# Batch-norm statistics and a per-tile normalisation on ScalarE ahead of the one-hot pass of a two-layer graph network

### Which function is being tuned?

```python
def _layernorm(x, axis=-1, eps=1e-05):
    m = jnp.mean(x, axis=axis, keepdims=True)
    v = jnp.var(x, axis=axis, keepdims=True)
    return (x - m) / jnp.sqrt(v + eps)

h = jnp.maximum(_layernorm(x, axis=-1), 0.0)
msg_sum = segment_sum(h[src], dst)            # first layer: mean over the edges of a target
h1 = relu(batchnorm(msg_sum / max(deg, 1) @ Wl.T + bl + h @ Wr.T))
x = x + h1
h = jnp.maximum(_layernorm(x, axis=-1), 0.0)
# second layer, twice: segment_max(h[src] @ W_msg + edge_attr @ W_edge, dst) + h @ W_root + b
x = x + second_layer(h)
```

### What was edited?

1. x's first block of 20 tiles is loaded ahead of the targets (`dst_a`).
2. The statistics are taken by 100 batch-norm instructions (`bn_stats`), one for each tile, and five short operations for each block of 20 tiles (`variance`). Centring, the squares and the two reductions are gone.
3. The normalisation and the Relu are one ScalarE activation for each tile, with `rstd` as scale and `shift` as bias, for the first four blocks of 20 tiles (`ACT_BLOCKS`); for the fifth, VectorE does it with one `tensor_scalar` for each tile. GpSimd's scaling is gone.
4. GpSimd's second rest writes the low part as bf16 into `Hs` itself; ScalarE's copy of the low part is gone.
5. The steps for x are put at other places in VectorE's and ScalarE's lists, among the work on the targets; the last first rests stand behind the first members of the one-hot pass.

```diff
-            sp.dma_start(dst_a, dst.rearrange("(p j) -> p j", p=FP_)).then_inc(s_dsta, 16)
             for n in range(XB):
                 at = slice(n * XT, (n + 1) * XT)
                 node_dma(sp, X[:, at, :], x_v[:, at, :], s_xblock[n])
+                if n == 0:
+                    sp.dma_start(dst_a, dst.rearrange("(p j) -> p j", p=FP_)).then_inc(s_dsta, 16)
...
@@ GpSimd
-            for n in range(LB + 3):
-                if n < LB:
-                    at = slice(n * LT, (n + 1) * LT)
-                    pool.wait_ge(s_norm, n + 1)
-                    pool.tensor_tensor(X[:, at, :], X[:, at, :],
-                                       rstd[:, at].unsqueeze(2).to_broadcast([NP, LT, D]), ALU.mult) \
-                        .then_inc(s_scaled, 1)
-                if n >= 3:
-                    at = slice((n - 3) * LT, (n - 2) * LT)
-                    pool.wait_ge(s_mid, n - 2)
-                    pool.tensor_tensor(X[:, at, :], X[:, at, :], Hs[:, at, D:2 * D], ALU.subtract).then_inc(s_r2, 1)
+            for n in range(LB):
+                at = slice(n * LT, (n + 1) * LT)
+                pool.wait_ge(s_mid, n + 1)
+                pool.tensor_tensor(Hs[:, at, 2 * D:3 * D], X[:, at, :], Hs[:, at, D:2 * D], ALU.subtract) \
+                    .then_inc(s_low, 1)
...
@@ ScalarE
-            act.wait_ge(s_dst, 16)
-            act.wait_ge(s_fread, 1)
-            nc.scalar.copy(dst_f, dst_i).then_inc(s_dstf, 1)
-            for n in range(LB + 4):
-                (square, root, high, middle and low part of the lots n to n - 4)
+            def mid_part(n):
+                at = slice(n * LT, (n + 1) * LT)
+                act.wait_ge(s_r1, n + 1)
+                nc.scalar.copy(Hs[:, at, D:2 * D], X[:, at, :]).then_inc(s_mid, 1)
+
+            for n in range(XB):
+                at = slice(n * XT, (n + 1) * XT)
+                act.wait_ge(s_var, n + 1)
+                nc.scalar.activation(ln_a[:, at], ln_b[:, at], ACT.Sqrt, scale=1.0 / D,
+                                     bias=eps[0:NP, :]).then_inc(s_std, 1)
+                if n < ACT_BLOCKS:
+                    act.wait_ge(s_norm, n + 1)
+                    for t in range(n * XT, (n + 1) * XT):
+                        nc.scalar.activation(X[:, t, :], X[:, t, :], ACT.Relu, bias=shift[:, t:t + 1],
+                                             scale=rstd[:, t:t + 1]).then_inc(s_scaled, 1)
+                act.wait_ge(s_scaled, (n + 1) * XT)
+                for m in range(n * XT // LT, (n + 1) * XT // LT):
+                    at = slice(m * LT, (m + 1) * LT)
+                    nc.scalar.activation(Hs[:, at, 0:D], X[:, at, :], ACT.Relu).then_inc(s_hi, 1)
+                if n == 2:
+                    act.wait_ge(s_dst, 16)
+                    act.wait_ge(s_fread, 1)
+                    nc.scalar.copy(dst_f, dst_i).then_inc(s_dstf, 1)
+                if n >= 2:
+                    for m in range((n - 2) * XT // LT, (n - 1) * XT // LT):
+                        mid_part(m)
+                if n == 3:
+                    convert(0, -1, 0)
+                    convert(1, -1, 1)
+            for m in range(LB - 2 * (XT // LT), LB):
+                mid_part(m)
...
@@ VectorE
+            def block_stats(n):
+                at = slice(n * XT, (n + 1) * XT)
+                dve.wait_ge(s_xblock[n], 32)
+                for t in range(n * XT, (n + 1) * XT):
+                    nc.vector.bn_stats(stats[:, t, :], X[:, t, :]).then_inc(s_tst, 1)
+                dve.wait_ge(s_tst, (n + 1) * XT)
+                variance(at)
+
+            def block_scale(n):
+                scale_and_shift(slice(n * XT, (n + 1) * XT), n + 1)
+
+            def scale_tiles(n):
+                dve.wait_ge(s_norm, n + 1)
+                for t in range(n * XT, (n + 1) * XT):
+                    ts(X[:, t, :], X[:, t, :], rstd[:, t:t + 1], shift[:, t:t + 1], ALU.mult, ALU.add) \
+                        .then_inc(s_scaled, 1)
+
+            def first_rest(n):
+                at = slice(n * LT, (n + 1) * LT)
+                dve.wait_ge(s_hi, n + 1)
+                stt(out=X[:, at, :], in0=X[:, at, :], scalar=0.0, in1=Hs[:, at, 0:D], op0=ALU.max,
+                    op1=ALU.subtract).then_inc(s_r1, 1)
...
             link(ts(ramp_t[:, :], ramp_p[:, 0:2 * TILES], -0.5 * TILES - 0.5, None, ALU.add))
+            block_stats(0)
             dve.wait_ge(s_dsta, 16)
...
                 tt(first_oh[b], ...).then_inc(s_foh, 1)
-            centre(0)
+            block_scale(0)
+            block_stats(1)
...
             dve.sem_inc(s_tabs, 1)
+            block_scale(1)
             dve.wait_ge(s_tabT, 1)
...
             chunk_index(1, 1)
+            block_stats(2)
+            first_rest(0)
+            block_scale(2)
+            first_rest(1)
+            block_stats(3)
+            first_rest(2)
+            block_scale(3)
+            first_rest(3)
+            block_stats(4)
             dve.wait_ge(s_dstf, 1)
...
             ts(diag[:, :], ident[:, :], spans[:, 0:1], None, ALU.mult).then_inc(s_diag, 1)
-            for n in range(1, LB + 3):
-                (centre(n), sum of squares, reciprocal and first rest of the lots n to n - 3)
-            dve.wait_ge(s_norm, LB)
-            link(tt(shift[:, :], ln_c[:, :], rstd[:, :], ALU.mult))
+            block_scale(4)
+            scale_tiles(4)
...
+            first_rest(4)
+            first_rest(5)
             members(0, -1, 0)
+            first_rest(6)
             split(0, 0)
+            for n in range(7, LB):
+                first_rest(n)
             dve.wait_ge(s_noded, 16)
             blocks(dve, sparse)
```

More of the change, by code:

```diff
@@ L69 @@
 XB = 5
+ACT_BLOCKS = 4
 EPS = 1e-5
@@ L271, in gnn_kernel @@
         s_same = sem("s_same")
-        s_cen = sem("s_cen")
-        s_sq = sem("s_sq")
         s_var = sem("s_var")
@@ L282, in gnn_kernel @@
         s_low = sem("s_low")
-        s_sq2 = sem("s_sq2")
+        s_tst = sem("s_tst")
         s_dsta = sem("s_dsta")
@@ L784, in evacuate @@
                     nc.scalar.copy(total[odd][:, :], total_ps).then_inc(s_tcopy, 1)
-            convert(0, -1, 0)
-            convert(1, -1, 1)
             blocks(act, evacuate)
@@ L814, in split_messages @@
                         at = slice((n - 2) * LT, (n - 1) * LT)
-                        act.wait_ge(s_r2, LB * k + n - 1)
+                        act.wait_ge(s_r2, LB * (k - 1) + n - 1)
                         nc.scalar.copy(ml_parts[:, at, 1, :], sq[n % 2]).then_inc(s_low, 1)
@@ L873, in _ @@
             groups(act, store_x, batch_norm)
-            act.wait_ge(s_var, LB + 1)
+            act.wait_ge(s_var, XB + 1)
             nc.scalar.activation(ln_a[:, :], ln_b[:, :], ACT.Sqrt, scale=1.0 / D,
                                  bias=eps[0:NP, :]).then_inc(s_std, 1)
-            act.wait_ge(s_norm, LB + 1)
+            act.wait_ge(s_norm, XB + 1)
             def second_norm(g, s, i):
@@ L1118, in scale_and_shift @@
                     op1=ALU.mult).then_inc(s_norm, 1)
-            def centre(n):
-                at = slice(n * LT, (n + 1) * LT)
[L1123 to L1127, removed]
+            def block_stats(n):
[13 more added lines that the diff above has]
+            def first_rest(n):
+                at = slice(n * LT, (n + 1) * LT)
+                dve.wait_ge(s_hi, n + 1)
+                stt(out=X[:, at, :], in0=X[:, at, :], scalar=0.0, in1=Hs[:, at, 0:D], op0=ALU.max,
+                    op1=ALU.subtract).then_inc(s_r1, 1)
             dve.wait_ge(s_const, CONSTS)
@@ L1460, in _ @@
             variance(slice(0, TILES))
-            scale_and_shift(slice(0, TILES), LB + 1)
+            scale_and_shift(slice(0, TILES), XB + 1)
             def copy_transposed(g, s, i):
```

### What did one profiled run look like?

How to read it: one execution, slowest core, us unless ns; L and a number is a source line. 1 busy time by engine, 2 the same in 40 slices (tenths; PEclk the granted TensorE clock), 3 DMA queues, 4 the chain that set the end, 5 groups by cost and what they waited for, 6 DMA issues and landing times.

```text
span 10436.6 us, 244793 instructions
## 1 busy us (share of the span) xinstructions
PE 8887.7 (85%) x62027; PEld 5980.2 (57%) x62027; DVE 6918.7 (66%) x15519; ACT 2020.0 (19%) x3206; POOL 6575.9 (63%) x6345
## 2 busy tenths in 40 slices
PE   4999999997778888888888887788888888888882
PEld 4999999996544444444444444544444454444441
DVE  7999999995465655565565565465565566556554
ACT  5777777774400000000000000100000000000000
POOL 3333333331077777777777777777777777777777
PEclk9999999998589999999999998699999999999996
DMA  1000000001033333333333333333333333333333
GB/s 39 12 13 12 12 13 13 12 13 44 19 95 100 101 100 102 100 101 101 100 99 101 100 102 93 80 101 99 100 101 99 102 100 100 102 100 99 101 100 81
DMA packets 536030, 798.53 MB, mean 77 GB/s; under 512 B 232971, under 2 KB 365009, under 8 KB 535585
## 3 DMA queue, kind: packets, MB, share of 16 engines
q0 software_dynamic: 201920, 313.12, 15.1%
q10 hardware_dynamic: 91808, 310.46, 7.7%
q1 hardware_dynamic: 242234, 174.20, 6.4%
HBM read 470.75 MB, written 327.92 MB: 77 GB/s over the span
## 4 chain that ended last, share of the span: by engine, by line
POOL 52%; PE 25%; issue 19%; DVE 2%; DMA 1%; ACT 0%; POOLq 0%; DVEq 0%; SPq 0%; ACTq 0%
POOL lower L693 52%; PE psum L956 15%; PE psum L947 7%; PE psum L916 1%; PE psum L910 1%; DMA lower<-states,lidx 1%; PE psum L1000 0%; DMA arena<-in_dst 0%; POOL lower L702 0%; PE psum L1001 0%; PE psum L964 0%; PE psum L963 0%; POOLq L691 0%; DVE XA L1126 0%; DVE lower L1243 0%
## 5 line engine op out<-in xcount | busy, mean ns | idle before, releaser
L693 POOL DMA_INDIRECT lower<-table,idx x5736 | 5502.6, 959 | 2136.0 <-issue 1765.9
L1048 PE MATMUL psum<-arena,work 125*128 125x384 bf16 x19200 | 3577.0, 353 | 968.1 <-DVE work L1342 968.1
L1048 PEld LDWEIGHTS psum<-arena,work 125*128 125x128 bf16 x19200 | 1994.8, 105 | 2609.4 <-DVE work L1342 1109.1
L1372 DVE TENSOR_TENSOR lower<-lower,psum 128x384 f32<-128x384 f32 x1564 | 771.1, 547 | 2527.8 <-DMA lower<-table 1471.4
L1380 DVE SCALAR_TENSOR_TENSOR lower<-lower,mask 128x96 f32<-128x96 f32 x5728 | 1838.0, 321 | 204.1
L792 ACT ACTIVATE mask<-same 128x12 f32 (+1 forms) x522 | 70.8, 206 | 7126.0 <-DVE carry L1384 7068.7
L682 POOL DMA_INDIRECT sums_dram<-total,sidx x123 | 304.1, 2472 | 1460.2 <-ACT total L784 1445.9
L1243 DVE TENSOR_TENSOR lower<-ramp_p,arena 128x4096 bf16<-128x4096 bf16 x492 | 1126.0, 2289 | 62.7 <-PE psum L947 41.8
L1029 PE MATMUL psum<-We,lower 128*128 128x384 f32 x3124 | 1089.5, 492 | 90.9 <-DVE lower L1372 82.1
L947 PE MATMUL psum<-lower 128*128 128x100 bf16 x15744 | 1051.5, 208 | 11.8 <-DVE lower L1243 8.9
L947 PEld LDWEIGHTS psum<-lower 128*128 128x128 bf16 x15744 | 935.3, 98 | 83.5 <-issue 5.5
(11 more groups left out here) (220 smaller groups left out, 4931.4 us busy)
## 6 DMA issues: line engine op xcount, KB each, us to landing
states<-lower ACTq DMA_DIRECT2D x520, 576.0 KB
lower<-table SPq DMA_DIRECT2D x8320, 0.4 KB
lower<-table ACTq DMA_DIRECT2D x8320, 0.4 KB
lower<-in_ea_main SPq DMA_DIRECT2D x520, 192.0 KB
lower<-table,idx POOLq DMA_INDIRECT x5736
srcbc<-in_src_pe SPq DMA_DIRECT2D x384, 62.5 KB
XA<-in_x SPq DMA_DIRECT2D x10, 840.0 KB
idx<-in_src SPq DMA_DIRECT2D x520, 6.0 KB
```

The lines of the kernel that those rows point to most:

```text
L693: pool.indirect_dma_start(out=gbuf[b][:, n, :], out_offset=None, in_=table[:, :], in_offset=bass.IndirectOffsetOnAxis(ap=idx[b][:, n:n + 1 ...
L1048: last = nc.tensor.matmul(to, one_hot[e][j][:, r, :], of, start=g == 0 and m == 0, stop=g == PG - 1 and m == 2)
L1372: tt(rows, rows, bank[b % 2 * QG + q][:, 0:n * D], ALU.add).then_inc(s_qadd[k], 1)
```

### How long did it take before?

| what | value |
|---|---|
| time before, median of 3 runs | 10441.72 us (10441.51 to 10447.34) |
| the profiled execution's time | 10438.37 us |
| its span | 10436.6 us |
| mean granted TensorE clock of the span | 0.917 |
| VectorE busy, 54 to 136 us | 64.58 of 82 us |
| ScalarE busy, 54 to 136 us | 42.53 of 82 us |
| GpSimd busy, 54 to 136 us | 48.55 of 82 us |
| TensorE busy, 54 to 136 us | 0.47 of 82 us |
| TensorE busy, 136 to 2400 us (one-hot pass) | 2255.96 of 2264 us |

### Faster or slower?

New time over old: 0.9987, so close to no change.

The changed kernel takes 10427.03 us (median of 20 runs, 10421.61 to 10433.41) against 10441.34 us for the kernel before (20 runs beside them): ratio 0.9987, 95% interval 0.9981 to 0.9992. It is 14.3 us faster, 0.13%; the interval reaches from 8 to 20 us. The forecast was 10414 us, 27.7 us under the time before.

The account below looks back on a forecast made before the run. TensorE was taken as saturated from the first one-hots, ScalarE as the new bound ahead of them. ScalarE's root at about 89 us plus VectorE's tail gave one-hots at 105 us, 28 us earlier: 10414 us, 8 in 10 between 10398 and 10431.

Parts of the forecast that it names:

- one for one behind the start: From the first one-hot on, TensorE is saturated; what the stage ahead saves, 28 us, should reach the end in full.
- ScalarE's chain: Ahead of the one-hots: four blocks at 7.6 us of activations plus 2.0 us of high parts, fifth block's root about 89 us.
- The tail on VectorE: From the fifth block's root to the first one-hots: VectorE's remaining work, from about 89 us to 105 us.
- 1 to 2 us for sharing with GpSimd: Allowance on VectorE, before the first one-hots, for running beside GpSimd: 1 to 2 us.
- twenty scalings: VectorE's 20 scalings after the fifth block's root, put at 3.5 us by estimate.
- six first rests: VectorE's six first rests ahead of the one-hots, at 1.27 us each, 7.6 us in all.
- last low parts: The last low part follows the first one-hots, at 108 to 111 us; block 0 of the one-hot pass absorbs it.
- way to the other side: ScalarE and VectorE wait on each other, rests take 2 us or more, TensorE's clock falls earlier: 10455 us; no separate chance.
- The load order: At the stage's beginning: targets queue behind x's first block, costing 4 us by estimate; the block's statistics hide in the wait.
- Nothing is given back behind the start: After the first one-hots, the whole saving of 28 us was to reach the end, with no later loss.

Follow-up runs that it names:

- the second pair: Second traces: the changed kernel run again unedited, ratio 0.9986 to the kernel before; the kernel before run again unedited, 10441.86 us.
- the two edited kernels before: The kernel before without GpSimd's scaling and second rest on x, 10421.47 us; the kernel before with 84 memsets and 46 copies added, 10460.82 us.

### Why was the prediction right in its direction and nearly twice too large?

The time before was 10441.3 us, the time after 10427.0 us; the prediction said 10414 us, with 8 in 10 between 10398 and 10431 us. The measured time lies in that range, near its slow end. The gain of 0.13% is in the class "within 0.2%", to which the prediction gave a chance of 0.28, and not in "faster by over 0.2%", to which it gave 0.68.

**What bounds the change (one for one behind the start): right.** The prediction took it that from the first one-hots on TensorE is saturated, so that what the stage saves reaches the end. The start here is TensorE's first one-hot product. Among the changed kernels this holds within 0.3 us in two cases: with memsets that moved TensorE's start 22.0 us later the time grew by 21.7 us; with GpSimd's second rests left out the start came 13.3 us earlier and the time fell by 13.4 us. With nearly all work on x left out the start came 52.8 us earlier and the time, from four runs, fell by 56.5 us. The kernel before without GpSimd's work on x gained 20.4 us from a start 19.7 us earlier.

**The main cause of the gain.** The stage ahead of TensorE's pass is 20.3 us shorter: TensorE's first one-hot product begins at 117.25 us and not at 137.51 us. The old stage was bound by VectorE, 7.39 us for each lot of ten tiles, of which the centring took 2.86 us beside a GpSimd subtraction (the second rest) and 1.16 us without it. With GpSimd's two operations left out of the old kernel, a lot took 5.28 us and TensorE's pass began at 118.2 us, 19.7 us earlier: what GpSimd's share cost the old stage, in slowed VectorE operations and in waits for its results, was worth about as much as the whole change gained. The change removes the centring, which paid most of the slowing in a lot, and GpSimd's multiplication; it keeps the subtraction, and other VectorE operations now stand beside it. What the batch-norm statistics or ScalarE's activations bring by themselves was not run. The prediction named VectorE as the old bound and the centring as slowed beside GpSimd.

**ScalarE's chain: right, and slightly too long.** The prediction made ScalarE, which normalises four of the five blocks of 20 tiles, the new bound and let it reach the fifth block's square root at 89 us; it did at 86.5 us, with 7.27 us for twenty activations (7.6 us were assumed). These 2.5 us hid a part of the next error.

**The tail on VectorE, "1 to 2 us for sharing with GpSimd": the step that failed.** From that root to the first one-hots the prediction counted 16 us; the trace has 23.0 us. The twenty scalings took 4.88 us and not the 3.5 us of the estimate, the six first rests 11.9 us and not 7.6 us, and two short operations (`shift`, the bias of the normalisation, and `srcm`, the masked source numbers of a block) 1.91 us each where they take 0.18 and 0.29 us alone. The prediction also took the first one-hots to be free of GpSimd, though it had GpSimd's last low parts run until 108 to 111 us: they ran until 115.4 us, and the first pair of one-hots took 7.6 us and not 4.1 us. With GpSimd's second rests left out and nothing changed on VectorE, all of these fell to their short values, and the kernel was 13.4 us faster than the changed one. So the sharing, sized at 1 to 2 us, cost 12 us by these rows and 13 us by the start. The scalings are an error of another kind: they took 4.88 us without GpSimd too. The mean of 1.27 us for a first rest, from the kernel before, was the wrong row to size it by: there most first rests fell into gaps of GpSimd's list (1.10 us), and the centring beside its subtraction, 2.86 us, had the price of an overlap. The prediction had this case as part of its way to the other side, "the rests run at the centring's 2 us or more beside GpSimd": the six took 1.98 us on average.

The Trainium skill's page "SBUF — State Buffer", section "SBUF: two separate sides", says that VectorE and GpSimd take a shared pair of ports in turns for a whole instruction, and that a VectorE operation with two SBUF inputs needs it against a GpSimd operation that reads SBUF. The traces agree: the two-input operations went from 1.15 to some 2.8 us and from 0.18 to 1.91 us beside GpSimd's subtractions, and GpSimd's subtractions, 1.9 us each while VectorE was idle or waited for them (3.85 us for two), took 3.04 us each beside the last rests and one-hots (12.16 us for four).

**The load order: charged as a cost only.** The prediction charged 4 us for the targets behind x's first block (3.4 us in the trace: 31.29 less 27.85 us) and took the block's statistics as hidden in the wait. With the new lists and the old order of loads the block was there at 32.74 us (the targets, in the kernel before, at 27.85 us), and the kernel was 4.9 us slower. The new order is worth 5 us to the new stage, with VectorE's list as it stands. The Trainium skill's page "DMA: Bandwidth & Descriptors", section "Why a DMA increments its semaphore by 16 and not by 1", says that such a transfer is spread over the largest number of engines up to 16 that divides the slowest dimension of both sides. By that rule, an estimate, the targets' 125 rows go to 5 of 16; that the load of the targets held up the block behind it, and by 25 us, agrees, but no view here shows which engines carried it.

**Nothing is given back behind the start: missed by about 6 us, cause open.** The saving of 20.3 us at the start is one of 14.3 us at the end. The traces place the loss in the two passes of gathers: the one-hot pass, the dense part, the part between the passes and the tail agree within some 2 us in two traces of each kernel, and in the first pass GpSimd's 2868 gathers take 2746.2 and 2746.5 us in those of the kernel before and 2755.7 and 2762.3 us in those of the changed one, with equal idle time. The second pass is alike in the first pair of traces (3630.2 and 3630.1 us) and 10 us longer in the changed kernel in the second. The traces do not give the size: those of the kernel before are of executions 3.0 and 5.2 us shorter than the medians, those of the changed kernel 1.4 and 10.2 us longer, and the second pair ran on different chips. That the early start is not the cause has support from both sides: held up to 140.1 us, the changed kernel was still 4.6 us slower behind the start than the kernel before, and the kernel before with a start of 118.2 us lost nothing. Which part of the changed program does it is not shown: with the semaphores' old numbers, with the old order of loads, and in the kernel before with the changed kernel's count of instructions on two engines, the time behind the start was each time 1.9 us over that of the kernel before, between the two answers, and the changed kernel without these edits was not run on that chip. The 5 to 6 us are also no larger than the half-widths of the intervals of single comparisons (6 to 9 us); they rest on two comparisons of the changed kernel with the same result (14.3 and 14.5 us) and, on the chip of the second of them, on the two edited kernels with memsets and without GpSimd's second rests (4.6 and 4.8 us).

Together: the stage gave 8 us less than predicted (20.3 where 28 us were in the sum: 2.5 us early on ScalarE, 7.0 us late on VectorE's way to the first one-hots, 3.5 us for the first pair of them), and what lies behind the start took back 6 us; 14.3 us remained of 27.7.

### What carries over to other kernels?

When work on VectorE is laid out beside GpSimd, price each two-input operation by its slow row (the one that overlaps) and not by its mean, and follow GpSimd's last operations past the point where VectorE moves on: here they nearly doubled the first two operations of the next stage. Before rewriting a stage, leave out the second engine's share once and see what the first engine's steps cost alone. When a load is moved ahead of another, look at what lands behind it: a block that arrives while an engine waits anyway is free, and the same block behind a slow load is not.

### What did the runs show of the hardware?

- The 2868 gathers of a pass take 2746 to 2768 us in the traces here, with a median of 944 or 947 ns for one. In the first pass the two traces of the kernel before have 2746.2 and 2746.5 us, the two edited kernels before 2748.9 and 2752.7 us, and the seven traces of changed kernels 2754.8 to 2763.1 us; in the second pass the two kinds overlap (2756.4 to 2761.6 and 2756.1 to 2768.3 us). Between the two first traces the surplus of the first pass sits in few gathers (over 980 ns: 275 of 2868 before, 333 after).
- TensorE's granted clock differed between the two first traces while TensorE was nearly idle. In stretches of the kernel after (stretch, its us, busy us and instructions of PE, PEld, DVE, ACT and POOL, granted clock, DMA share, GB/s):

```profile
50.00:60.00 10.00, 0.00 (x0) 0.00 (x0) 7.26 (x37) 9.36 (x23) 4.36 (x4) 0.50 0.23 55
60.00:120.00 60.00, 2.98 (x29) 2.40 (x30) 49.55 (x110) 35.20 (x64) 28.92 (x12) 0.50 0.00 1
```

Of the kernel before, same columns:

```profile
130.00:140.00 10.00, 2.71 (x26) 2.14 (x27) 8.17 (x10) 2.87 (x5) 3.49 (x2) 1.00 0.05 13
...
146.00:158.00 12.00, 8.62 (x89) 6.84 (x88) 11.90 (x9) 7.70 (x11) 0.64 (x1) 0.57 0.02 6
```

In the kernel after it was at half level, 1.2 GHz, after the first products on the targets had ended; in the kernel before it was still 1.00, 2.4 GHz, from 130 to 140 us, though TensorE had stood idle there for 86.7 us and not 49.6 us, and fell to 0.57 only from 146 to 158 us. Once the pass ran, both were back at 1.00, and the pass has the same length in both (2344.6 and 2344.9 us), so no part of the result is put down to it.
